# A fused attention block: one middle stage ahead of the first batch, weights loaded by first use, and a new slot table for the steps around it

## Chip, cores and metric

One Trainium2 chip, one NeuronCore. The time is device microseconds of one execution, and the figure compared is the median over several executions.

## The reference, cut to what matters

Two cross-attention layers over the same context, with an MLP between them. There are 32 batches of 56 queries and 1500 keys, of width 256.

```python
# layer 0: 16 heads of 16
q = layer_norm(x) @ q_w + q_b;  k = ctx @ k_w + k_b;  v = ctx @ v_w + v_b
hidden = x + softmax(q k^T / sqrt(16)) v @ cproj_w + cproj_b
h = hidden + gelu(layer_norm(hidden) @ fc_w + fc_b) @ proj_w + proj_b        # inner width 1024
# layer 1: 32 query heads of 8, 8 key heads, a mask of 56 x 1500 added to the scores of each batch
q = h @ Wq + bq;  k = ctx @ Wk + bk;  v = ctx @ Wv + bv
a = softmax(q k^T / sqrt(8) + mask) v @ Wo + bo
out = layer_norm(a + h) * gamma + beta
```

## The kernel before, in words

The program has two blocks that run one after the other. `attention0` (lines 92 to 608) does layer 0's attention and leaves its sums in memory. `fused1` (from line 611) does all the rest, and the change touches it alone.

**Units, slots, pairs.** In `fused1` a batch has 4 units of 8 query heads, a unit has 4 slots, and 2 batches make a pair, so a pair has 32 slots (`at` = 0 to 31). All engines walk the same list of slots (`slots`, L739), each in its own program order. In a slot TensorE does, in this order: three row-maximum matmuls for a unit ahead (`max_scores`, L1237, 6 slots ahead; three PSUM banks `mx`), three tiles of exp scores (`exp_scores`, L1249: one mask matmul L1261 and two products L1264 each), the slot's side step or steps in the one PSUM bank `pj`, and in even slots the probabilities times the values of half a unit (`use_probs`, L1277, "PV"). VectorE reduces the three `mx` banks with the mask added (L1075). At each unit's fourth part, in the slots 1, 5, 9, ... of a pair, it also splits the maxima in three bf16 parts (`split_max`, L1080). ScalarE does the exponentials (L962).

**Side steps.** Keys and values of a later batch are projected in three chunks (`project_kv`, L1292, copied out by ScalarE L969) and the values transposed in three (`transpose_values`, L1303). The *middle* of a pair of batches takes layer 0's sums to layer 1's queries in nine steps: `sums`, `o_t`, `cproj`, `y_t`, `fc0`, `fc1`, `proj`, `x_t`, `q`. The *last* stage takes layer 1's sums to the output: `sums`, `o_t`, `oproj`. The tables KV_AT, T_AT, MID, MID_FIRST and LAST (L630 to L634) give each step its slot. VectorE's part of a step stands one to four slots behind it (L1190 to L1216): `hidden`, `inverse_root` and `normalize_rows` 1, 2 and 3 slots behind `cproj`; GELU's argument and product 2 and 4 behind each `fc`; `add_mlp` 1 behind `proj`; `split_queries` 1 behind `q`; `final_rows`, `inverse_root` and `store_rows` 1, 2 and 3 behind `oproj`. `pj` is one bank, so `bank_free` (L1230) makes each side step wait until the step ahead of it has been read out.

**Queues.** SyncE issues nearly every load in order (L804 to L842). For each unit it sends 12 DMAs of key rows (L793), 2 of query rows (L797) and 2 of mask rows (L802). It waits for the unit four back to be scored first, since there are four stacks. It also stores the 12 parts of a pair's queries to memory (`store_queries`, L773), from where L797 reads them. GpSimd splits the mask (`split_mask`, L856, its first instruction L860) and the keys (`split_keys`, L874) of each batch in bf16 parts.

**The front.** The list of slots starts two batches ahead, so 32 slots run ahead of the first exp tile. Before, those do the middles of pair 0 and pair 1 whole (MID_FIRST, and the same 15 slots on), the projections of batches 0 and 1 and the transposes of batch 0. ScalarE first issues 16 loads of constant rows and 18 of weights (L938 to L945), then waits for all 18 weights, those of the last stage included:

```python
            act.wait_ge(s_weights, 16 * len(weights))
            act.wait_ge(s_mid_w, 16 * len(mid_weights))
```

GpSimd (L915) and VectorE (L1061) wait for the same 18. A middle in steady state is done for pair p + 2 during pair p.

## Time and profile before

| what | value |
|---|---|
| median of 3 runs | 3267.21 us (3261.82 to 3268.68) |
| the profiled execution's own time | 3276.05 us |
| its span | 3274.3 us, 106480 instructions |
| mean granted TensorE clock | 0.977 |
| `attention0` | to about 1418 us of the span |
| front of `fused1` | 1420.0 to 1554.0 us |
| 16 pairs of batches | 1554.0 to 3258.4 us (start of the last slot's exp tiles) |
| tail | to 3274.3 us |

A row's engine is PE (TensorE), PEld (its weight loads), DVE (VectorE), ACT (ScalarE), POOL (GpSimd) or SP (SyncE); a name with q is that engine's queue issuing DMAs. L1075 is line 1075 of the kernel before. Times are us from the span's start unless a row says ns. A row of busy time gives the stretch, its length, the busy time and count of PE, PEld, DVE, ACT and POOL, the granted TensorE clock, the busy share of the DMA engines and GB/s. In brackets stands how long the engine sat idle before the group, and what ended that.

### The profile page before, as it was taken

The numbers are of one execution on the slowest core, as the hardware profiler recorded it, in microseconds if no ns is written. First come the engines' busy times: TensorE is split into PE (matmuls) and PEld (weight loads), VectorE is DVE, ScalarE is ACT, GpSimd is POOL, SyncE is SP. The second block draws the span as 40 slices with busy tenths as digits, with TensorE's granted clock in tenths as the row PEclk, the third lists the DMA queues.
The fourth block names the chain that finished last, engine by engine and source line by source line (L and its number), as shares of the span: only waits on it lengthen the run. The fifth ranks groups of instructions, "written<-read, shape, count | busy, mean of one in ns | idle before, by whom it ended". The sixth has DMA issues, their size and how long they took to land.

```text
span 3274.3 us, 106480 instructions
## 1 busy us (share of the span) xinstructions
PE 3060.4 (93%) x43936; PEld 1924.9 (59%) x43936; DVE 2138.1 (65%) x5540; ACT 1541.3 (47%) x3537; POOL 1521.4 (46%) x1442
## 2 busy tenths in 40 slices
PE   5999999999999999946999999999999999999998
PEld 2566656666666666623566666666666666666655
DVE  3555555555555554424777887788778887888785
ACT  0333333333333333321655565555555555565555
POOL 3555555555554554406335463545254535453540
PEclk9999999999999999967999999999999999999999
DMA  7767767777777777642333333333333333333331
GB/s 152 168 150 169 170 159 160 167 162 164 168 170 157 171 170 164 128 121 55 99 90 105 97 103 96 105 93 103 94 106 93 106 92 106 96 106 97 94 77 34
DMA packets 325226, 402.31 MB, mean 123 GB/s; under 512 B 214940, under 2 KB 227996, under 8 KB 324744
## 3 DMA queue, kind: packets, MB, share of 16 engines
q1 hardware_dynamic: 302112, 387.36, 48.8%
q10 hardware_dynamic: 22632, 8.16, 1.4%
q8 instruction: 348, 5.70, 0.8%
q14 instruction: 134, 1.10, 0.1%
HBM read 149.98 MB, written 16.52 MB: 51 GB/s over the span
## 4 chain that ended last, share of the span: by engine, by line
PE 41%; DVE 12%; SPq 1%; issue 1%; ACTq 1%; DMA 0%; ACT 0%; POOL 0%; DVEq 0%
PE a_pv L1286 8%; DVE a_mx L1075 8%; PE a_ex L1261 8%; PE a_mx L1245 7%; PE a_ex L1264 7%; PE a_pj L1298 5%; PE a_pj L1328 3%; PE a_pj L1335 2%; PE a_pj L1316 1%; DVE a_pair_max L1075 1%; DVE a_act_t L1133 1%; PE a_ex L1273 1%; ACTq L945 1%; DVE a_square L1121 1%; PE a_pj L1308 1%
## 5 line engine op out<-in xcount | busy, mean ns | idle before, releaser
L1075 DVE CUSTOM_DVE_ANT_0 a_mx<-a_mx,a_mask_f 128x500 f32<-128x500 f32 x1536 | 1000.4, 708 | 326.3 <-PE a_mx L1245 324.5
L962 ACT ACTIVATE a_probs<-a_ex 128x448 f32<-128x448 f32 x1536 | 724.4, 545 | 488.1 <-PE a_ex L1264 486.6
L447 DVE TENSOR_REDUCE a_neg_max<-a_mx 128x1 f32<-128x1500 f32 x256 | 440.3, 1720 | 426.0 <-PE a_mx L482 426.0
L1264 PE MATMUL a_ex<-a_stack_q,a_stack_k 112*128 112x224 bf16 (+1 forms) x3072 | 551.6, 260 | 0.0
L1261 PE MATMUL a_ex<-a_i,a_stack_m 120*128 120x448 bf16 x1536 | 548.0, 357 | 0.0
L343 ACT ACTIVATE a_probs<-a_ex 128x448 f32<-128x448 f32 x768 | 362.9, 549 | 383.2 <-PE a_ex L494 383.2
L860 POOL TENSOR_SCALAR a_mask_f<-a_mask_f 128x1500 f32<-128x1500 f32 x32 | 127.8, 3994 | 697.4 <-DMA a_mask_f<-in_amask 676.6
L536 PE MATMUL a_pj<-a_w_sb,a_ctxt 128*128 128x256 f32 (+1 forms) x1536 | 391.7, 398 | 11.2 <-issue 7.2
L275 POOL CAST a_k_parts<-a_k 128x512 bf16<-128x512 f32 (+1 forms) x192 | 115.1, 599 | 597.8 <-DVE a_k L425 597.8
L1264 PEld LDWEIGHTS a_ex<-a_stack_q,a_stack_k 112*128 112x128 bf16 (+1 forms) x3072 | 302.0, 98 | 144.6 <-issue 1.3
L553 PE MATMUL a_pj<-a_ctxt,a_w_sb 128*128 128x512 f32 (+1 forms) x768 | 376.4, 613 | 9.9 <-DVE a_k L425 8.6
L1245 PE MATMUL a_mx<-a_stack_k,a_stack_q 48*128 48x500 bf16 x1536 | 342.4, 382 | 34.2 <-DVE a_pair_max L1075 32.9
L1286 PE MATMUL a_pv<-a_probs,a_v_sb 128*9 128x112 f32 x12288 | 349.4, 260 | 0.0
L536 PEld LDWEIGHTS a_pj<-a_w_sb,a_ctxt 128*128 128x128 f32 (+1 forms) x1536 | 276.6, 190 | 97.0 <-ACT a_v_sb L322 30.4
L1286 PEld LDWEIGHTS a_pv<-a_probs,a_v_sb 128*9 128x9 f32 x12288 | 283.7, 91 | 28.2 <-issue 10.8
L322 ACT COPY a_v_sb<-a_pj 128x512 f32<-128x512 f32 x192 | 112.5, 586 | 377.0 <-PE a_pj L536 377.0
L425 DVE SCALAR_TENSOR_TENSOR a_k<-a_pj,a_bk_sb,a_kmask 128x512 f32<-128x512 f32 (+1 forms) x192 | 141.8, 738 | 188.9 <-PE a_pj L553 164.8
L1261 PEld LDWEIGHTS a_ex<-a_i,a_stack_m 120*128 120x128 bf16 x1536 | 149.3, 97 | 189.1 <-issue 167.4
L494 PEld LDWEIGHTS a_ex<-a_stack_q,a_stack_k 100*128 100x128 bf16 x6144 | 189.1, 96 | 86.5 <-issue 70.9
L517 PE MATMUL a_pv<-a_probs,a_v_sb 128*17 128x56 f32 x12288 | 211.9, 214 | 20.5 <-issue 20.4
L281 POOL TENSOR_TENSOR a_k_parts<-a_k_rest,a_k_parts 128x512 bf16<-128x512 f32 (+1 forms) x192 | 218.3, 1137 | 15.4
L277 POOL TENSOR_TENSOR a_k_rest<-a_k,a_k_parts 128x512 f32<-128x512 f32 (+1 forms) x192 | 217.5, 1133 | 15.5
(133 smaller groups left out, 3838.2 us busy)
## 6 DMA issues: line engine op xcount, KB each, us to landing
a_stack_k<-a_k_parts SPq DMA_DIRECT2D x384, 375.0 KB
a_ctxt<-in_ctx_t SPq DMA_DIRECT2D x64, 1500.0 KB, 6.5
a_stack_k<-a_mask_p SPq DMA_DIRECT2D x256, 164.1 KB
a_stack_k<-a_k_parts SPq DMA_DIRECT2D x1536, 23.4 KB
a_mask_f<-in_amask SPq DMA_DIRECT2D x64, 328.1 KB
q_stack<-a_q_parts SPq DMA_DIRECT2D x378, 28.0 KB, 2.0
a_kmask<-in_kmask SPq DMA_DIRECT2D x32, 187.5 KB, 7.5
a_stack_q<-q_stack SPq DMA_DIRECT2D x64, 84.0 KB
```

The costliest lines, as they stand in the source:

```text
L277: nc.gpsimd.tensor_tensor(rest, src, dst[:, 0], ALU.subtract).then_inc(s_kp, 1)
L281: nc.gpsimd.tensor_tensor(dst[:, 2], rest, dst[:, 1], ALU.subtract).then_inc(s_kp, 1)
L343: nc.scalar.activation(probs[(3 * ss + j) % NP][:], ex[j][:, 0:COLS], ACT.Exp).then_inc(s_exp, 1)
L447: nc.vector.tensor_reduce(neg_max[w % 2][:, pair:pair + 1], mx[:, :, 0:CH], AX.XY, ALU.max, negate=True).then_inc(s_mxd, 1)
L536: mm = nc.tensor.matmul(pj[0:rows, t * D:(t + 1) * D], ctxt[(b + 1) % 2][:, kt, at:at + rows], w_sb[:, kt, 1, :], start=(kt == 0), stop=(k ...
L553: mm = nc.tensor.matmul(pj[:, 0:size], w_sb[:, kt, 0, m:m + 128], ctxt[b % 2][:, kt, chunk(n % 3)], start=(kt == 0), stop=(kt == KT - 1))
L962: nc.scalar.activation(probs[t % NP][:], ex[slot % 3][:, 0:COLS], ACT.Exp).then_inc(s_exp, 1)
L1075: nc.vector.tensor_tensor_reduce(out=mx[j][:, 0:CH], in0=mx[j][:, 0:CH], in1=mask_f[x][:, c * CH:(c + 1) * CH], scale=1.0, scalar=-3.40282 ...
L1245: nc.tensor.matmul(mx[j][:, 0:CH], stack_q[s][rows, 2 * pair:2 * pair + 2, :], stack_k[s][rows, pair // 2, c * CH:(c + 1) * CH], start=Tru ...
L1261: nc.tensor.matmul(dst[:, 0:COLS], stack_m[n % 2][0:ROWS_MASK, keys], i2[0:ROWS_MASK, :], start=True, stop=False, skip_group_check=True)
L1264: mm = nc.tensor.matmul(dst[:, g * 4 * LQ:(g + 1) * 4 * LQ], stack_k[s][0:ROWS_EXP[g], g, keys], stack_q[s][0:ROWS_EXP[g], 4 * g:4 * g + 4 ...
L1286: mm = nc.tensor.matmul(pv[32 * j:32 * j + VW, 0:2 * LQ], v_sb[n % 2][0:rows, slot, 2 * (w % UB) + j // 2, :], probs[(SLOTS * w + slot) % ...
```

## The change

The tables: each side step gets a slot of its own, the first four steps of a middle are done for pair p + 2 late in pair p (negative MID) and the other five for pair p + 1 early in pair p. Ahead of the first exp tile stand the middle of pair 0 whole and the first four steps of pair 1. The weights are cut in three lists with a semaphore each, and every user waits for its own list. SyncE loads the middle's inputs and the small weights ahead of the first context. In the front, SyncE and ScalarE share the first units' key rows and the first queries' stores. SyncE stores the next pair's queries at the start of the pair's second batch, not of its first. GpSimd waits for those queries ahead of its mask split in the second batch, and its order of small steps changes. ScalarE's copies of projections and values come behind its middle steps. Left out here: further waits on `s_mlp_w` and `s_last_w` at each user, and the loops that call the new functions.

```diff
-    KV_AT = ({0: 0, 3: 1, 7: 2}, {1: 0, 3: 1, 5: 2})
-    T_AT = ({11: 0, 12: 1, 14: 2}, {6: 0, 7: 1, 10: 2})
-    MID = {"sums": 1, "o_t": 4, "cproj": 9, "y_t": 13, "fc0": 18, "fc1": 20, "proj": 25, "x_t": 28, "q": 30}
-    MID_FIRST = {"sums": 1, "o_t": 2, "cproj": 3, "y_t": 6, "fc0": 7, "fc1": 8, "proj": 12, "x_t": 13, "q": 14}
-    LAST = {"sums": 5, "o_t": 8, "oproj": 15}
+    KV_AT = {0: 0, 1: 1, 2: 2, 21: 0, 23: 1, 24: 2}
+    KV_FIRST = {1: (0, 0), 3: (0, 1), 5: (0, 2), 11: (1, 0), 15: (1, 1), 16: (1, 2)}
+    T_AT = {5: 0, 9: 1, 10: 2, 27: 0, 28: 1, 30: 2}
+    T_FIRST = {18: 0, 19: 1, 20: 2}
+    MID = {"sums": -13, "o_t": -10, "cproj": -7, "y_t": -3, "fc0": 6, "fc1": 8, "proj": 13, "x_t": 15, "q": 17}
+    MID_FIRST = {"sums": 0, "o_t": 2, "cproj": 4, "y_t": 6, "fc0": 7, "fc1": 8, "proj": 12, "x_t": 13, "q": 14}
+    LAST = {"sums": 3, "o_t": 7, "oproj": 11}
...
         def middles(p, stage, at):
-            if p < 0:
-                return tuple(m for m in range(2) if MID_FIRST[stage] + 15 * m == at)
-            return (p + 2,) if MID[stage] == at and p + 2 < PAIRS else ()
+            ahead, when = (2, MID[stage] + 32) if MID[stage] < 0 else (1, MID[stage])
+            first = (0,) if p < 0 and MID_FIRST[stage] == at else ()
+            return first + ((p + ahead,) if when == at and 1 <= p + ahead < PAIRS else ())
+
+        def projections(b, at):
+            if b < 0:
+                return (KV_FIRST[at],) if at in KV_FIRST else ()
+            return ((b + 2, KV_AT[at]),) if at in KV_AT and b + 2 < B else ()
+
+        def transposes(b, at):
+            if b < 0:
+                return ((0, T_FIRST[at]),) if at in T_FIRST else ()
+            return ((b + 1, T_AT[at]),) if at in T_AT and b + 1 < B else ()
...
+        mlp_weights = [(bp[:], row(d["bp"], D)), (bf[:], d["bf"][:]),
                        (wf[:], d["wf"].rearrange("(k p) n -> p k n", p=128)),
                        (wp[:], d["wp"].rearrange("(k p) n -> p k n", p=128)), (bq[:], d["bq"][:]),
-                       (wq[:], d["wq"].rearrange("(k p) n -> p k n", p=128)), (gather1[:], d["gather1"][:]),
-                       (bv1[:], d["bv1"][:]), (wo[:], d["wo"].rearrange("(k p) n -> p k n", p=128)),
-                       (bo[:], row(d["bo"], D)), (ga[:], row(d["gamma"], D)), (be[:], row(d["beta"], D))]
+                       (wq[:], d["wq"].rearrange("(k p) n -> p k n", p=128)), (i2[:], d["i2"][:])]
+        last_weights = [(gather1[:], d["gather1"][:]), (bv1[:], d["bv1"][:]),
+                        (wo[:], d["wo"].rearrange("(k p) n -> p k n", p=128)), (bo[:], row(d["bo"], D)),
+                        (ga[:], row(d["gamma"], D)), (be[:], row(d["beta"], D))]
...
+        def store_queries(eng, p, tiles):
+            x = p % 2
+            eng.wait_ge(s_qs, p + 1)
+            for m in tiles:
+                for r in range(6):
+                    eng.dma_start(q_rows[m, :, r, :, p * S:(p + 1) * S],
+                                  q_parts[x][:, Q_PART[r], m, :]).then_inc(s_qst[x], 16)
+
+        def load_keys(eng, w, groups):
+            s, u, n = w % 4, w % UB, w // UB
+            eng.wait_ge(s_kp, 8 * (n + 1))
+            wait(eng, s_scored, SLOTS * (w - 3))
+            for g in groups:
+                first = PROD[g].start
+                for r in range(6):
+                    eng.dma_start(stack_k[s][first + r:first + 48:6, g, 0:LK],
+                                  k_parts[n % 2][16 * u + g:16 * u + 16:2, K_PART[r], :]).then_inc(s_stack[s], 16)
...
-            load_ctx(0, 0)
+            load_middle(0)
             sp.wait_ge(s_base, BASES)
             for dst, src in weights:
                 sp.dma_start(dst, src).then_inc(s_weights, 16)
-            for p in range(2):
-                load_middle(p)
+            load_ctx(0, 0)
             load_mask(0, 0)
...
+            load_middle(1)
             sp.wait_ge(s_init, MEMSETS)
             sp.wait_ge(s_rows, 16 * 24)
 
-            for b in range(-2, B):
+            for w in range(2):
+                load_keys(sp, w, range(1))
+            store_queries(sp, 0, range(1))
+            for w in range(2):
+                load_rows(w)
+            for b in range(-1, B):
                 p = b // 2
                 for u in range(UB):
                     w = UB * b + u
-                    if u == 0 and b % 2 == 0 and p >= 0 and p + 1 < PAIRS:
-                        store_queries(p + 1)
                     if u == 0 and batch_in(b + 3) and b + 3 >= 2:
                         wait(sp, s_kd, NCH * (b + 2))
                         load_ctx(b + 3, (b + 3) % 2)
-                    if b == -2 and u == 3:
-                        store_queries(0)
-                    if unit_in(w + 4):
-                        load_stack(w + 4)
+                    if u == 0 and b % 2 == 1 and p >= 0 and p + 1 < PAIRS:
+                        store_queries(sp, p + 1, range(KT))
+                    if 2 <= w + 4 < NU:
+                        load_keys(sp, w + 4, range(HK))
+                        load_rows(w + 4)
...
+            bias_x(0)
+            split_mask(0)
             for b in range(-2, B):
                 p = b // 2
                 if b % 2 == 0 and p >= 1:
                     bias_out(p - 1)
-                if batch_in(b + 1):
+                if b % 2 == 1 and 1 <= p + 1 < PAIRS:
+                    pool.wait_ge(s_qs, p + 2)
+                if b >= 0 and batch_in(b + 1):
                     split_mask(b + 1)
-                if b % 2 == 0 and p >= 0 and p + 2 < PAIRS:
+                if b % 2 == 0 and p + 1 < PAIRS:
+                    bias_residual(p + 1)
+                if b % 2 == 0 and p + 2 < PAIRS:
                     bias_x(p + 2)
+                if batch_in(b + 2):
+                    split_keys(b + 2)
                 if b % 2 == 1 and p >= 1:
                     scale_y(p - 1)
-                if batch_in(b + 2):
-                    split_keys(b + 2)
-                if b % 2 == 0:
-                    for m in ((0, 1) if p < 0 else (p + 2,)):
-                        if m < PAIRS:
-                            bias_residual(m)
...
+            for dst, src in mid_weights:
+                act.dma_start(dst, src).then_inc(s_mid_w, 16)
+            for dst, src in mlp_weights:
+                act.dma_start(dst, src).then_inc(s_mlp_w, 16)
             for x in range(4):
                 for g in range(HK):
                     act.dma_start(stack_k[x][NEG[g], g, 0:LK], d["ones"][0:3]).then_inc(s_rows, 16)
                     pad = PAD[g].stop - PAD[g].start
                     act.dma_start(stack_k[x][PAD[g], g, 0:LK], d["ones"][4:5].to_broadcast([pad, LK])).then_inc(s_rows, 16)
-            for dst, src in mid_weights:
-                act.dma_start(dst, src).then_inc(s_mid_w, 16)
+            for dst, src in last_weights:
+                act.dma_start(dst, src).then_inc(s_last_w, 16)
...
+                if p < 0 and at == MID_FIRST["q"] + 1:
+                    store_queries(act, 0, range(1, KT))
+                for n, c in projections(b, at):
+                    copy_kv(n, c)
+                for n, c in transposes(b, at):
+                    copy_values(n, c)
+                if p < 0 and at == MID_FIRST["proj"]:
+                    load_keys(act, 0, range(1, HK))
+                if p < 0 and at == max(KV_FIRST) + 1:
+                    load_keys(act, 1, range(1, HK))
...
-            dve.wait_ge(s_mid_w, 16 * len(mid_weights))
```

## Rows read from the trace of the kernel before

**Rows 1.** The page: busy us, share of the span, instructions

```profile
PE 3060.4 (93%) x43936; PEld 1924.9 (59%) x43936; DVE 2138.1 (65%) x5540; ACT 1541.3 (47%) x3537; POOL 1521.4 (46%) x1442
```

**Rows 2.** Stretches: us, busy PE PEld DVE ACT POOL, PEclk, DMA, GB/s

```profile
1420.00:1457.00 37.00, 3.75 (x4) 1.17 (x4) 4.76 (x13) 0.27 (x1) 0.77 (x7) 0.55 1.00 258
...
1526.00:1554.00 28.00, 17.71 (x56) 8.13 (x54) 18.07 (x56) 4.00 (x11) 21.93 (x16) 0.62 0.27 68
```

**Rows 3.** Timeline of the front: start us, us, engine line op out<-in xcount

```profile
1443.63 0.45 ACTq L945 DMA_DIRECT2D a_be<-in_L_xattn_beta  x1
...
1456.73 0.69 ACT L969 ACTIVATE a_kv<-a_pj,a_bkv 128x512 f32<-128x512 f32 x1 [39.10 <-DMA a_be<-in_L_xattn_beta]
...
1460.23 0.61 PE L1322 MATMUL a_pj<-a_ident,a_o_n 112*128 112x112 f32 x2 [1.00 <-DVE a_o_n L1101]
...
1477.88 2.04 PE L1335 MATMUL a_pj<-a_y_t,a_wf 128*128 128x112 f32 x16 [0.75 <-ACT a_kv L969]
1477.89 1.43 POOL L880 CAST a_k_parts<-a_kv 64x1500 bf16<-64x1500 f32 x1 [19.70 <-ACT a_kv L969]
...
1489.25 6.48 PE L1328 MATMUL a_pj<-a_wp,a_act_t 128*112 128x256 f32 x16 [6.12 <-DVE a_act_t L1139]
...
1498.41 0.33 DVE L1161 TENSOR_SCALAR a_q<-a_pj,a_bq 128x112 f32<-128x112 f32 x1 [2.21 <-PE a_pj L1335]
...
1500.23 0.39 DVE L1169 TENSOR_TENSOR a_q_parts<-a_q_rest,a_q_parts 128x224 bf16<-128x224 f32 x1
```

**Rows 4.** Timeline of TensorE in the front: first row-maximum matmuls, first exp tile

```profile
1525.87 0.59 PE L1245 MATMUL a_mx<-a_stack_k,a_stack_q 48*128 48x500 bf16 x3
...
1553.98 0.55 PE L1261 MATMUL a_ex<-a_i,a_stack_m 120*128 120x448 bf16 x1
```

**Rows 5.** Busy time over 13 pairs of batches, then over the next pair

```profile
1661.85:3069.65 1407.80, 1373.17 (x17265) 862.03 (x17265) 1123.20 (x3668) 826.38 (x1963) 662.18 (x507) 1.00 0.37 99
3069.65:3171.30 101.65, 98.26 (x1256) 57.93 (x1255) 79.76 (x262) 58.06 (x134) 48.14 (x37) 0.98 0.33 83
```

**Rows 6.** Busy time in single slots of one pair of batches, same columns

```profile
2350.39:2354.51 4.12, 3.87 (x65) 2.47 (x64) 3.87 (x15) 1.93 (x5) 0.00 (x0) 1.00 0.15 36
2362.91:2365.98 3.07, 3.07 (x62) 1.99 (x61) 2.80 (x9) 1.67 (x4) 0.00 (x0) 1.00 0.20 37
...
2400.80:2405.43 4.63, 3.61 (x69) 2.40 (x69) 2.40 (x8) 2.40 (x6) 0.86 (x2) 1.00 0.44 104
2410.97:2413.26 2.29, 2.04 (x14) 1.06 (x13) 2.22 (x9) 1.42 (x3) 0.00 (x0) 1.00 0.14 33
```

**Rows 7.** The chain of waits in order of time: start us, us, what

```profile
1571.11 1.27 PE a_pv L1286 x48
...
1609.67 1.73 PE a_pj L1298 x4
```

**Rows 8.** Timeline of VectorE: inverse root, first and last instruction

```profile
2349.87 0.15 DVE L1112 TENSOR_SCALAR a_scaled<-a_aggr 112x1 f32<-112x1 f32 x1
...
2351.88 0.21 DVE L1123 TENSOR_SCALAR a_rstd<-a_square,a_rstd 112x1 f32<-112x1 f32 x1
```

**Rows 9.** Timeline of VectorE: the maxima's split, first and last; a GELU step

```profile
2384.76 0.17 DVE L1083 TENSOR_REDUCE a_neg<-a_pair_max 128x4 f32<-128x12 f32 x1
...
2385.63 0.17 DVE L1095 TENSOR_REDUCE a_neg_parts<-a_neg 128x4 bf16<-128x12 f32 x1
...
2389.05 1.14 DVE L1133 SCALAR_TENSOR_TENSOR a_act_t<-a_act_t,a_fx 128x448 f32<-128x448 f32 x1
```

**Rows 10.** The line that normalizes: duration ns min/median/max, first and last start

```profile
L1127 DVE TENSOR_SCALAR a_y<-a_h,a_aggr,a_rstd x16: 409/1947/3586, 1723.5 to 3269.9; 112x256 f32<-112x256 f32 x16
```

**Rows 11.** Timeline of SyncE's queue in one pair

```profile
2323.22 8.84 SPq L778 DMA_DIRECT2D q_stack<-a_q_parts  x12
...
2332.80 8.98 SPq L793 DMA_DIRECT2D a_stack_k<-a_k_parts  x12
```

**Rows 12.** Timeline of TensorE's weight loads in the same pair

```profile
2344.26 0.11 PEld L1245 LDWEIGHTS a_mx<-a_stack_k,a_stack_q 48*128 48x128 bf16 x3 [0.52 <-DMA a_stack_q<-q_stack]
```

46 lines of the change are left out of this document (16 added, 30 removed).

## The prediction

> **What bounds the kernel now.** I read the page first: TensorE is busy for 93% of the span and no other engine for over 65% [rows 1]. Then I read the busy time by stretches, because that share is an average. Two stages inside `fused1` differ. Over 13 whole pairs of batches TensorE is busy for 1373.2 of 1407.8 us, and a pair takes 1407.8 / 13 = 108.3 us [rows 5]. Ahead of the first exp tile (1420 to 1554, 134 us) it is mostly idle: 3.75 of the first 37 us, at a granted clock of 0.55, and 17.7 of the last 28 at 0.62 [rows 2]. So the timeline of the front and the slots of one pair are what to read.
>
> In the front, ScalarE's first copy starts at 1456.73 after 39.10 us of idle time that ended with the landing of `be`, which only the last stage uses; `be` was issued at 1443.63 [rows 3]. From there one chain runs through every engine: fc0 starts at 1477.88, proj at 1489.25, and the queries' last split ends at 1500.62. GpSimd's split of the first keys begins at 1477.89 [rows 3]. The second middle stands behind this, mixed with the first units. The first maxima start at 1525.87 and the first exp tile at 1553.98 [rows 4].
>
> In a pair, an even slot without a side step takes 3.07 us, all of it TensorE's [rows 6]. PV is 1.27 and a key chunk 1.73 [rows 7]. The rest of a slot is therefore 1.80. But an odd slot with nothing takes 2.29, in which VectorE is busy for 2.22 [rows 6]: the next maxima wait for their banks to be reduced. **So the rule is:** an even slot is 3.07 plus its step; an odd slot is 1.80 plus its step, though at least 2.29. Half a microsecond of side step is free in an odd slot.
>
> **The front, part by part.** The sum is made against the profiled execution (3276.05 us), 8.8 above the median.
> - *Weights by first use.* ScalarE no longer waits for `be`, but it issues as many DMAs ahead of its first copy. I take its start at 1444.5, just behind where the last issue stands now [rows 3]. Context 0 is now behind the small weights on SyncE; both queues share 258 GB/s [rows 2], so I take 1440 for its landing. The copy starts 12 us earlier. Bounds: 6 (a late context) and 16.
> - *One middle, its steps between batch 0's chunks.* From ScalarE's first copy to fc0 it is 21.2 us today [rows 3]. Two things leave this stretch. `sums` and its division are done ahead of the context's landing: 2.8 us, from 1457.5, behind the copy, to o_t's transposes at 1460.23 [rows 3]. And the third chunk (3.5 us at half clock, twice 1.73 [rows 7]) runs beside VectorE's normalizing and not behind it. So fc0 comes 14.9 us behind 1444.5, at about 1460. From fc0 to the last split it is 22.7 us [rows 3], unchanged, since batch 1's first chunk fits in the 6.12 us that TensorE waits ahead of proj [rows 3]. Queries at 1482.5, 18 earlier. The waits added at fc0, `bias_fc` and `bias_residual` cost nothing, since every load of today's front has landed by 1456.7, when the last of them, `be`, releases ScalarE; if the MLP's weights land behind 1460, each us is one us.
> - *Key split.* GpSimd starts it with the third chunk's copy, now at about 1458 and not at 1477.89 [rows 3], 24 us ahead of the queries. It costs nothing under that cover. GpSimd does the mask split of batch 0 ahead of it, and SyncE's first key rows are queued behind it.
> - *Behind the queries.* 12 stores are now 6 on each of two queues: 8.84 / 2 = 4.4 us [rows 11]. SyncE's half of the key rows of two units goes out before that, ScalarE's half of unit 0 behind tanh and of unit 1 behind its last chunk (4.5 us each by the 8.98 for 12 [rows 11]). TensorE's path is longer: behind the queries stand two chunks (7 at half clock), ScalarE's 12 issues that its copies are queued behind (9), three transposes and three steps of middle 1 (4.5): 20.5 us, while the query and mask rows land by about 1493. The first maxima start at about 1503, against 1525.87. The second middle's MLP has left the front.
> - *To the first exp tile.* Six slots of reductions (2 us each [rows 6]), hidden (1.2), an inverse root (2.2 [rows 8]), a split of maxima (1.0 [rows 9]), 0.8 of latencies: about 17 us on VectorE. First exp tile at 1520, **34 us earlier**. Bounds 24 and 42.
>
> **The pairs, by the rule.** The old table has empty odd slots 27, 29 and 31; the new one only 31. I add all 32 slots, with 1.73 for a chunk [rows 7] and the other steps scaled from it by their columns (fc 1.8 each, proj 3.4, the last stage's sums 1.5, all others under 1): 105.8 us for the old table and 105.5 for the new one, 0.3 gained. What the rule leaves out are VectorE's arrears. Old: slot 12 takes 4.12 where 3.07 and a transpose (0.4) make 3.5, after an inverse root in slot 11; slot 26 takes 4.63 where 3.6 is due [rows 6], as its transpose needs the bank that `add_mlp` reads one slot late. With smaller ones they make 2.5. The new table gives proj's reader two slots, so slot 26's 1.0 goes, and cproj's inverse root keeps its 0.7. New arrears: GELU's product and argument (1.1 to 1.5 each [rows 9]) stand in slot 10 behind short slots: VectorE owes 1.9 + 1.0 + 1.9 + 2.4 = 7.2 for slots 9 and 10, TensorE 5.9, so slot 11 loses 0.9. The queries' split (2.2 us [rows 3]) in slot 18 loses 1.0 the same way. Sum 2.6. A pair's own gain is 0.2 to nothing.
> - *SyncE's store moved.* The 12 stores (8.84 us) now stand ahead of the second batch's first unit. Today the same stores and the next unit's key rows (11 us more with query rows) end in a weight load that waited 0.52 us for `stack_q` and started just as the slot wanted it [rows 11, 12]: no margin. In the new order I count from unit 7's load (11 us), context (0.7), stores (9), unit 8's keys and queries (10.5), landing 2: done 33 to 34 us behind slot 16, wanted at 32.7. I take 0.5 us of stall a pair; bounds 0 and 2.
> - *GpSimd's wait.* In the second batch its mask split starts behind the queries' split (slot 19) and not at slot 18. Behind it stand the split of keys and `scale_y`; they end near slot 28, needed by SyncE from slot 32. Cost nothing while that lead of 4 slots stands; without it, each us is one us of stall. ScalarE's copies, now behind its middle steps, cost nothing while it is busy for 1.4 of 2.3 us in an odd slot [rows 6]; in slot 9 up to 0.5, which I leave to the bounds.
> - *`store_rows` moved from slot 18 to 14.* Its median is 1.95 us and its longest 3.59, against 0.41 alone [rows 10], where GpSimd's mask instruction runs. At slot 14 GpSimd is idle: 0.35 us a pair back. The Trainium skill, SBUF — State Buffer, "Who interferes with whom", puts this down to a port pair that VectorE and GpSimd lock for a whole instruction; by that rule `normalize_rows` of the middle, now in slot 28 near the end of GpSimd's work, could wait for a whole `scale_y` instruction, which speaks against the change.
>
> So a pair comes to 108.3 + 0.4, in bounds -0.6 and +1.7: +5 over 13 pairs. The second middle is not gone but moved: the pair at 3069.65 has none today (101.65 us [rows 5]) and will have fc0 to q of pair 15: a full pair less sums, o_t, cproj (0.3 + 0.2 + 0.4) and the inverse root's 0.7, so about 106.5: +5. Pairs 0 and 15: nothing. **Sum: -34 + 5 + 5 = -24**: 3252 for a profiled execution, 3243 for the median.
>
> **Rivals.**
> 1. *The arrears shrink* and a pair gains 0.6 us. For: slot 26 and `store_rows` are real losses. Against: slots 11 and 18. -34 - 8 + 4 = -38: 3229.
> 2. *Stack 8 comes late* by 1.5 us in each pair. For: no margin today. Against: the even batch gets its margin back. -24 + 15 = -9, and with the later start of the next units 3250 to 3262.
> 3. *The front gains little*: ScalarE's issues or the contexts' landing hold it to 1452, and GpSimd's key split then sets the queries' rows: gain 20. 3257.
> 4. *Slower.* SyncE's queue becomes the bound of the second batch: the mechanism of 2, where every later load of that batch is issued late too. It is in the 15 pairs with a store; it decides from 24 / 15 = 1.6 us a pair above my 0.5. At 3 us: 3243 + 38 = 3281. Against: SyncE waits today for scores ahead of most units.
> 5. *Port rule*: `normalize_rows` waits 0.7 us in each pair and VectorE has arrears there: +10, 3253. The rows show such waits at slot 18 only [rows 10].
>
> **How the numbers follow.** Forecast with its small errors 0.57, rival 1 0.13, rival 2 0.10, rival 3 0.07, rival 4 0.06, rival 5 0.07. A measurement tells 0.2%, 6.5 us, from no change. Below 3260.7 lie the forecast, 1, 5 and most of 2 and 3: faster 0.86; the same 0.08; slower 0.06. The range goes from rival 1 with a front of 40 (3223) to rival 2 with a front of 30 (3263).
>
> **What would show it.** ScalarE's first copy near 1445 and not behind `be`; the queries' split near 1483; the first maxima near 1503, the first exp tile near 1520. Slots 27 and 29 at 2.3 with a side step in them, 26 at 3.2, 11 at 3.5. `store_rows` at 0.41 us. A weight load of slot 26 that waits for `stack_q` by over 1 us would be rival 2 or 4. A first exp tile behind 1535, or pairs above 110 us, would make the prediction wrong.

## The result and the profile after

The kernel after takes **3219.83 us** (median of 4 runs, 3218.57 to 3222.97) where the kernel before, beside it, takes 3267.94 us (4 runs, 3261.82 to 3273.12). The ratio is 0.9855, with a 95% interval of 0.9843 to 0.9868. The forecast was 3243.0, with a range down to 3223. So the change gained twice the 24 us forecast, and the time lies 3 us below the range's lower end. The profiled execution took 3220.42 us.

The page's first part, to read beside [rows 1] (busy us, share of the span, instructions):

```profile
PE 3049.8 (95%) x43936; PEld 1918.9 (60%) x43936; DVE 2083.0 (65%) x5540; ACT 1536.7 (48%) x3537; POOL 1505.5 (47%) x1442
```

The windows after answer to [rows 2, 5]: the first 37 us of the front, its last 28 us, 13 whole pairs, and pair 14.

```profile
core 0: us, PE busy (x) PEld busy (x) DVE busy (x) ACT busy (x) POOL busy (x), PEclk, DMA share, GB/s
1412.00:1449.00 37.00, 13.96 (x41) 7.87 (x41) 9.35 (x28) 3.41 (x7) 15.48 (x17) 0.64 0.96 255
1483.00:1511.00 28.00, 18.57 (x50) 6.38 (x51) 17.52 (x60) 3.22 (x9) 22.21 (x18) 0.50 0.55 172
1618.10:3009.96 1391.86, 1374.36 (x17265) 860.62 (x17265) 1075.18 (x3667) 822.50 (x1963) 647.99 (x507) 1.00 0.37 100
3009.96:3115.74 105.78, 103.70 (x1314) 64.31 (x1313) 79.17 (x268) 62.13 (x147) 49.22 (x38) 1.00 0.32 84
```

TensorE now has 13.96 us of work in the first 37 us, against 3.75. The 13 pairs take 1391.86 us against 1407.80: 107.07 a pair, not 108.3. TensorE is busy for as long as before (1374.4 and 1373.2 us), so the 16 us were idle time. Pair 14 takes 105.78 us against 101.65, because the middle stage of pair 15 now stands in it.

The timeline of the front after answers to [rows 3, 4]. In order: the last weight's issue, ScalarE's first copy, fc0, GpSimd's first key split, proj, the end of the queries' split, ScalarE's and SyncE's stores, the first maxima, the first exp tile.

```profile
1431.63 1.51 ACTq L974 DMA_DIRECT2D a_be<-in_L_xattn_beta  x1
1434.63 0.69 ACT L998 ACTIVATE a_kv<-a_pj,a_bkv 128x512 f32<-128x512 f32 x1 [24.62 <-PE a_pj L1334]
1446.44 3.60 PE L1371 MATMUL a_pj<-a_y_t,a_wf 128*128 128x112 f32 x16 [1.04 <-ACT a_y_t L1022]
1452.27 1.82 POOL L903 CAST a_k_parts<-a_kv 64x1500 bf16<-64x1500 f32 x1
1461.34 1.37 PE L1364 MATMUL a_pj<-a_wp,a_act_t 128*112 128x256 f32 x4 [3.20 <-DVE a_act_t L1174]
1471.20 0.39 DVE L1205 TENSOR_TENSOR a_q_parts<-a_q_rest,a_q_parts 128x224 bf16<-128x224 f32 x1
1471.63 1.37 ACTq L778 DMA_DIRECT2D q_stack<-a_q_parts  x2
1472.04 0.59 SPq L778 DMA_DIRECT2D q_stack<-a_q_parts  x1
1492.80 0.60 PE L1281 MATMUL a_mx<-a_stack_k,a_stack_q 48*128 48x500 bf16 x2
1510.75 0.55 PE L1297 MATMUL a_ex<-a_i,a_stack_m 120*128 120x448 bf16 x1
```

ScalarE's first copy is released by TensorE's chunk, no longer by the landing of `be`. The first layer's attention, which the change leaves alone, ended earlier in this profile (last matmul over at 1409.70, against 1417.33 before). So I count the front from there: the first exp tile comes 101.05 us behind it, against 136.65, a gain of 35.6. (Eight profiles with this front, the experiments below among them, lie between 99.0 and 103.5 us; there is one profile of the front before.) The slots then take 1691.54 us from the first exp tile to the last slot, against 1704.46 (12.9 less). What follows takes 16.33 against 15.83. Together: -35.6 - 12.9 + 0.5 = -48.0, the difference of the medians (48.1).

Of the 12.9 us, the 13 whole pairs give 15.9 and pairs 0 and 15 give 1.1; pair 14 takes 4.1 back.

### The profile page after: what moved, and what is told of

Same layout as the page of the kernel before. It is cut to its first block, busy times and chain, and to the rows that moved or that the text cites. A ratio compares the mean times of both kernels' runs of the same rounds, so it can differ in the third digit from the quotient of the medians.

```text
span 3218.6 us, 106574 instructions
## 1 busy us (share of the span) xinstructions
PE 3049.8 (95%) x43936; PEld 1918.9 (60%) x43936; DVE 2083.0 (65%) x5540; ACT 1536.7 (48%) x3537; POOL 1505.5 (47%) x1442
## 4 chain that ended last, share of the span: by engine, by line
PE 43%; DVE 12%; issue 1%; DMA 0%; ACT 0%; ACTq 0%; SPq 0%; POOL 0%; DVEq 0%
PE a_pv L1322 9%; PE a_ex L1297 8%; DVE a_mx L1110 8%; PE a_mx L1281 7%; PE a_ex L1300 7%; PE a_pj L1334 5%; PE a_pj L1364 3%; PE a_pj L1371 2%; PE a_pj L1352 1%; DVE a_pair_max L1110 1%; PE a_pj L1344 1%; PE a_ex L1309 1%; DVE a_square L1156 1%; DVE a_rstd L1158 0%; DMA a_ctxt<-in_ctx_t 0%
## 5 line engine op out<-in xcount | busy, mean ns | idle before, releaser
L1281 PE MATMUL a_mx<-a_stack_k,a_stack_q 48*128 48x500 bf16 x1536 | 355.0, 383 | 29.3 <-DVE a_pair_max L1110 23.1
```

The costliest lines, as they stand in the source:

```text
L1281: nc.tensor.matmul(mx[j][:, 0:CH], stack_q[s][rows, 2 * pair:2 * pair + 2, :], stack_k[s][rows, pair // 2, c * CH:(c + 1) * CH], start=Tru ...
```

## The experiments

Times of the experiments are on several chips, so each has its ratio to the kernel before on the same chip. What an edit does to a pair is read from its trace: the mean of pairs 1 to 13 (108.29 before, 107.07 after), and the mean of single slots (from the first exp matmul of a slot to the next).

### The kernel after again

> The kernel after, unchanged, beside the three that follow. The first layer's attention, which the change leaves alone, ended anywhere between 1404 and 1419 us in the profiles so far. Expected: 3217 to 3224 us, and if that stage is what varies, 1691 to 1692 us from the first exp tile to the last slot, whatever the whole time.

3217.51 us, ratio 0.9853 (0.9832 to 0.9875). The slots took 1689.99 us, 1.5 less than in the first profile and just outside what was expected; pair 15 accounts for it (85.08 against 86.55). A pair was 107.07 us again, to 0.01. The last matmul of the first layer ended at 1407.92. In the profiles of all these kernels it lies between 1403.9 and 1419.5: **a stage that no edit touches moves the time of one execution by up to 15 us**, so differences under 5 us are read from pairs, which repeat to 0.01 us here, and not from the time. The front repeats less well (101.05 and 103.46 us), and a difference in it is compared with the 4.4 us that its eight profiles spread over.

### GpSimd beside GELU

```diff
+                if b >= 0 and b % 2 == 0 and p + 1 < PAIRS:
+                    pool.wait_ge(s_fw, 2 * (p + 1) + 1)
                 if batch_in(b + 2):
                     split_keys(b + 2)
```

> The kernel after, with GpSimd's split of the even batch's keys held back until VectorE has normalised the rows of the middle stage, so that it runs beside GELU's steps in slots 9 to 12 instead of ahead of them in slots 6 to 9. VectorE's work, its order and its slots stay as they are. Theory (shared port: in the kernel before, GELU's steps took 1.2 to 1.5 us because GpSimd worked beside them, and 0.62 us after because it did not): GELU's two kinds of steps go back to about 1.2 and 1.5 us where GpSimd splits beside them, slot 11 loses about 0.9 us, and a pair gets 0.5 to 1.2 us longer: 3228 to 3238 us. Rival (the new slots alone give the gain, whoever works beside them): the steps may get longer, but the time stays within 3 us of 3220. Second rival (GELU's steps depend on their own operands only): they stay at 0.62 us.

3247.36 us, ratio 0.9932 (0.9912 to 0.9952): 25 us slower than the kernel after, and a pair at 108.95 us. Slot 11 grew from 2.67 to 4.20 us, slot 12 from 3.06 to 3.42, and no other slot by over 0.05. The groups of GELU's two steps (duration in ns: least, median, longest), first before, then after:

```profile
L1133 DVE SCALAR_TENSOR_TENSOR a_act_t<-a_act_t,a_fx x32: 624/1550/1851, 1481.7 to 3038.7; 128x448 f32<-128x448 f32 x32
L1139 DVE SCALAR_TENSOR_TENSOR a_act_t<-a_act_t,a_fx x32: 617/1221/1574, 1486.1 to 3044.0; 128x448 f32<-128x448 f32 x32
```

```profile
L1168 DVE SCALAR_TENSOR_TENSOR a_act_t<-a_act_t,a_fx x32: 612/621/1874, 1451.8 to 3049.1; 128x448 f32<-128x448 f32 x32
L1174 DVE SCALAR_TENSOR_TENSOR a_act_t<-a_act_t,a_fx x32: 616/622/1848, 1457.9 to 3054.0; 128x448 f32<-128x448 f32 x32
```

These are the groups of the kernel before and of the kernel after, without the edit. The timeline of slot 10 of pair 7, with the edit (each line: start, duration, engine, operation):

```profile
2312.04 3.70 POOL L911 TENSOR_TENSOR a_k_parts<-a_split_rest,a_k_parts 64x500 bf16<-64x500 f32 x3
2313.15 1.59 DVE L1176 SCALAR_TENSOR_TENSOR a_act_t<-a_act_t,a_fx 128x448 f32<-128x448 f32 x1
2314.67 1.55 DVE L1170 SCALAR_TENSOR_TENSOR a_act_t<-a_act_t,a_fx 128x448 f32<-128x448 f32 x1
```

The same slot after, where GpSimd's last instruction (L911) is over by 2294.7:

```profile
2293.54 1.13 POOL L911 TENSOR_TENSOR a_k_parts<-a_split_rest,a_k_parts 64x500 bf16<-64x500 f32 x1
...
2299.05 0.62 DVE L1174 SCALAR_TENSOR_TENSOR a_act_t<-a_act_t,a_fx 128x448 f32<-128x448 f32 x1
2299.59 0.62 DVE L1168 SCALAR_TENSOR_TENSOR a_act_t<-a_act_t,a_fx 128x448 f32<-128x448 f32 x1
```

The same two instructions take 0.62 us alone and 1.55 to 1.59 beside GpSimd's three subtractions, the last of which grows too (1.51 us, where one takes 1.13). Only the two steps of slot 10 meet GpSimd with this edit; those of slots 8 and 12 keep their 0.62. The rival, that only the new slots give the gain, is out: VectorE's slots were the same in both kernels. The loss of a pair (1.9 us) is larger than the 0.5 to 1.2 expected.

### GpSimd's new wait taken away

```diff
-                if b % 2 == 1 and 1 <= p + 1 < PAIRS:
-                    pool.wait_ge(s_qs, p + 2)
```

> The kernel after without GpSimd's wait for the queries' split: GpSimd starts the odd batch's mask split as soon as its mask is there, and VectorE's split of the queries in slots 17 to 19 runs beside it. Theory (shared port): the four subtractions of the split get longer by 0.2 to 0.5 us each, the queries' split ends about 1 us later, slots 19 to 20 lose 0.3 to 0.9 us more and the time is 3224 to 3234 us. Rival (the wait is worth nothing, since the mask split would fall elsewhere or the queries' split has slack): within 2 us of 3220. If GELU's steps stay clear of GpSimd, slots 10 to 12 do not change under either.

3281.82 us, ratio 1.0047 (1.0029 to 1.0064): **without this one wait the change would have been slower than the kernel before.** A pair takes 111.93 us, 4.9 more than after; slot 19 grew from 3.38 to 5.99 and slot 20 from 3.06 to 5.30. The slots from 10 to 12 did not move. The timeline where GpSimd's mask split meets the split of the queries:

```profile
2360.33 0.32 DVE L1197 TENSOR_SCALAR a_q_parts<-a_pj,a_bq 128x112 bf16<-128x112 f32 x1
2360.43 3.62 POOL L889 TENSOR_TENSOR a_split_rest<-a_mask_f,a_stack_m 56x500 f32<-56x500 f32 x3
2360.69 1.12 DVE L1200 TENSOR_TENSOR a_q_rest<-a_q,a_q_parts 128x224 f32<-128x224 f32 x1
2361.73 1.32 DVE L1201 TENSOR_TENSOR a_q_parts<-a_q,a_q_parts 128x224 bf16<-128x224 f32 x1
2363.09 1.21 DVE L1203 TENSOR_TENSOR a_q_parts<-a_q_rest,a_q_parts 128x224 bf16<-128x224 f32 x1
...
2366.81 0.55 PE L1295 MATMUL a_ex<-a_i,a_stack_m 120*128 120x448 bf16 x1
```

Three subtractions of 0.39 us each (after, L1202 to L1205; there are three, not the four expected) take 3.65 us together, each about as long as one of GpSimd's instructions. The next exp tile then starts at 2366.81, 6.08 us behind that of slot 19, and its first matmul takes 0.55 us, where it took 0.36 in slot 19. The granted clock says why; the windows view of slots 20 and 21:

```profile
2366.81:2376.03 9.22, 9.22 (x78) 4.61 (x77) 4.89 (x20) 3.66 (x8) 2.17 (x2) 0.69 0.27 66
```

It is 0.69 there, between its two levels of 1.2 and 2.4 GHz, and TensorE is busy throughout; just before, from 2362.8 to 2365.0, it had nothing to do. (Over the 13 pairs this gap is between 1.4 and 2.7 us; the kernel after has none above 1.2 us there.) The theory named the right instructions and priced them at a fifth: it took 0.3 to 0.9 us a pair, and it left out the clock, which slot 20 shows to cost about as much again as the wait.

### The transpose back behind proj

```diff
-    T_AT = {5: 0, 9: 1, 10: 2, 27: 0, 28: 1, 30: 2}
+    T_AT = {5: 0, 9: 1, 14: 2, 27: 0, 28: 1, 30: 2}
```

> The kernel after with TensorE's last transpose of a middle stage put in slot 14, directly behind the projection, as the kernel before had it in slot 26, instead of in slot 10 of the schedule's other order. It has to wait for VectorE's sum of the projection. Theory (the stall of slot 26 before, 1.35 us, was this wait, and the change took it away): slot 14 gets 1.0 to 1.4 us longer, the pair 0.8 to 1.4 us, the time 3232 to 3240 us. Rival (the stall came from VectorE's arrears and not from the transpose's place): slot 14 gets only the transpose's own 0.3 to 0.4 us that slot 10 gives up, and the time stays within 3 us of 3220.

3242.83 us, ratio 0.9913 (0.9893 to 0.9932); a pair 108.94 us, 1.87 more, which is above the 0.8 to 1.4 expected. Slot 14 takes 5.21 us instead of 3.20. The timeline of that slot names the wait, and VectorE's earlier work (the last stage's root, L1158) is why it is longer than the 1.0 us of slot 26 [rows 6]:

```profile
2333.62 0.21 DVE L1158 TENSOR_SCALAR a_rstd<-a_square,a_rstd 112x1 f32<-112x1 f32 x1
...
2335.74 0.42 DVE L1187 SCALAR_TENSOR_TENSOR a_out<-a_pj,a_hid_b 112x256 f32<-112x256 f32 x1
...
2336.22 0.46 PE L1344 MATMUL a_pj<-a_ident,a_kv 64*128 64x64 f32 x4 [1.37 <-DVE a_out L1187]
```

The theory holds: the wait for the sum is back. It is 1.37 of the slot's 2.0 us, and the transposes' own time about 0.4; the rest was not traced.

### The root one slot later

```diff
-                for m in middles(p, "cproj", at - 2):
-                    inverse_root(aggr, rstd, L0.eps)
                 for m in middles(p, "cproj", at - 3):
+                    inverse_root(aggr, rstd, L0.eps)
                     normalize_rows(y_n, hid, aggr, rstd, s_yn)
```

> The kernel after with the inverse root of the middle stage's normalisation issued in the same slot as the normalisation that uses it, one slot later than now. Theory (slots 27 and 28 together lose 0.86 us because the root holds VectorE for 2 us in one slot while the maxima of the next score tiles wait): with the root a slot later the loss is smaller by 0.3 to 0.5 us a pair, the time 3213 to 3216 us. Rival (the root's length decides, not its slot): the same loss a slot later, within 2 us of 3220. Second rival: the normalised rows come late for the transposes of slot 30 and the time is 3224 to 3235 us.

3214.39 us, ratio 0.9828 (0.9810 to 0.9847), which would fit the theory, but the trace does not: a pair is 107.09 us, as before the edit. Slot 28 fell from 4.13 to 3.45 and slot 29 rose from 2.19 to 2.91. The first rival holds: the loss is only moved. The median is 3 to 5 us below those of the kernel after, and their intervals overlap. What the profile has less of lies where the edit does not reach: in this profile the last matmul of the first layer ended at 1404.4, 5.3 us earlier than in that of after, and pair 15 took 83.92 us, not 86.55.

### The steps of the next pair earlier

```diff
-    KV_AT = {0: 0, 1: 1, 2: 2, 21: 0, 23: 1, 24: 2}
+    KV_AT = {0: 0, 1: 1, 2: 2, 23: 0, 25: 1, 26: 2}
-    MID = {"sums": -13, "o_t": -10, "cproj": -7, ...
+    MID = {"sums": -13, "o_t": -11, "cproj": -10, ...
```

> The kernel after with the next pair's first steps moved: the transposes of o_t from slot 22 to 21, the projection c from slot 25 to 22, and the second batch's three key chunks from slots 21, 23 and 24 to 23, 25 and 26. The inverse root then stands in slot 24, between two odd slots with a chunk, and not in slot 27. Theory (the 0.86 us lost in slots 27 and 28 come from 2 us of root in a place where TensorE's slots leave VectorE no time): slots 27 and 28 lose nothing, slots 24 to 26 lose at most 0.4, a pair 106.5 us, the time 3210 to 3215 us. Rival (the third chunk, two slots later, makes GpSimd's split of the keys late for SyncE): the wait moves to slots 32 and on, and the time is 3225 to 3250 us.

3227.8 us, ratio 0.9880 (0.9857 to 0.9903); a pair 107.69 us. The theory is right in its first half alone, and the rival's wait did not come. Slots 27 and 28 lose nothing now (2.28 and 3.45 us), so 0.86 us a pair was the root's price in its old place. But slot 23 takes 4.69 us where 3.53 are due: its key chunk has to wait for the bank that VectorE's sum `hid` still reads.

```profile
2342.93 1.98 PE L1334 MATMUL a_pj<-a_ctxt,a_w_sb 128*128 128x512 f32 x4 [0.91 <-DVE a_hid L1180]
```

### Four more stores ahead of unit 8

```diff
-                for r in range(6):
-                    eng.dma_start(q_rows[m, :, r, :, p * S:(p + 1) * S],
-                                  q_parts[x][:, Q_PART[r], m, :]).then_inc(s_qst[x], 16)
+                for r in (0, 1, 2, 3, 4, 5, 6, 7):
+                    eng.dma_start((q_rows if r < 6 else d["q_more"])[m, :, r % 6, :, p * S:(p + 1) * S],
+                                  q_parts[x][:, Q_PART[r % 6], m, :]).then_inc(s_qst[x], 16)
```

(The waits for the stores count up to 256 instead of 192; that part of the edit and the second tensor are left out here.)

> The kernel after with four more query stores in each pair, 16 instead of 12 (two of the six row groups of each tile go to a second scratch tensor too, which nothing reads). They stand in SyncE's queue ahead of unit 8's key and query rows. Theory (SyncE has about 1 us in hand at slot 26, as the rows of unit 8 are issued by 2345.5 and land about 2 us later, while slot 26 begins at 2349.7): four stores of 0.74 us add 3.0 us, slot 26 waits for stack_q by 1 to 2.5 us in each pair, and the time is 3238 to 3260 us, more if the granted clock falls behind the wait. Rival (the rows are issued early enough and SyncE's queue has 3 us or more in hand): within 3 us of 3220, and the wait for the rows stays at nothing.

3225.69 us, ratio 0.9885 (0.9862 to 0.9909); a pair 107.84 us, 0.77 more on average. The time lies between what the theory and its rival expect. The loss is not spread evenly: slots 25 and 26 together take 5.86 us in six of the 15 pairs, as without the edit, 6.0 to 6.9 in seven, and 9.68 and 9.25 in pairs 3 and 8. In pair 3 the weight load of the maxima shows rival 2 of the prediction:

```profile
1923.64 0.92 SPq L816 DMA_DIRECT2D a_stack_q<-q_stack  x2
...
1927.12 0.11 PEld L1281 LDWEIGHTS a_mx<-a_stack_k,a_stack_q 48*128 48x128 bf16 x3 [2.62 <-DMA a_stack_q<-q_stack]
```

So the mechanism that I feared is real, but the kernel after has more in hand than the 1 us that I read: in 13 of 15 pairs 3 us more of stores cost 1.0 us at most. The two others pay twice, for the wait and for the clock behind it. In pair 3 TensorE stands idle for 2.2 us and slot 25 takes 4.94 us instead of 2.66. Slot 26 then takes 4.75 instead of 3.20, with TensorE busy throughout and a granted clock of 0.64:

```profile
1927.65:1932.40 4.75, 4.75 (x66) 2.93 (x65) 2.90 (x9) 2.24 (x5) 4.54 (x5) 0.64 0.17 43
```

Pair 8 shows the same with a gap of 1.8 us (4.59 us for slot 26, at 0.66).

### The weights in three lists, in the kernel before

```diff
+            for dst, src in mid_weights:
+                act.dma_start(dst, src).then_inc(s_mid_w, 16)
+            for dst, src in mlp_weights:
+                act.dma_start(dst, src).then_inc(s_mlp_w, 16)
...
-            for dst, src in mid_weights:
-                act.dma_start(dst, src).then_inc(s_mid_w, 16)
+            for dst, src in last_weights:
+                act.dma_start(dst, src).then_inc(s_last_w, 16)
```

(and a wait for its own list ahead of each first use.)

> The kernel before with one part of the change alone: the weights in three lists by first use, each with its own semaphore, the middle stage's list first in ScalarE's queue. Both middle stages stay in front, and the table of slots is the old one. Theory (ScalarE's first copy waited for the landing of the last list, 39.4 us behind the last matmul of the first layer, where the kernel after needs 24.9): the first copy comes 12 to 15 us earlier, everything in front moves with it, and the time is 3268 - 13 = 3253 to 3257 us, with the pairs at 108.3 us as before. Rival (the front is bound by its chain through two middle stages and GpSimd, not by the weights): under 4 us of gain.

3248.87 us, ratio 0.9949 (0.9930 to 0.9968). The first copy starts 21.3 us behind the last matmul of the first layer (1419.46), not 39.4, and waits for TensorE:

```profile
1440.80 0.69 ACT L978 ACTIVATE a_kv<-a_pj,a_bkv 128x512 f32<-128x512 f32 x1 [21.02 <-PE a_pj L1309]
```

The first exp tile comes 119.6 us behind it, not 136.65, and the pairs stay at 108.29. The theory holds, and the time is below the 3253 to 3257 expected. **Put into the kernel before by itself, the order of the weights gives 17 of the front's 35.6 us**; the other 18.6 come with the second middle's departure and the new order of the steps, which no run took apart. These are one profile each.

### All weights awaited, in the kernel after

```diff
             act.wait_ge(s_mid_w, 16 * len(mid_weights))
+            act.wait_ge(s_mlp_w, 16 * len(mlp_weights))
+            act.wait_ge(s_last_w, 16 * len(last_weights))
```

> The kernel after, with ScalarE waiting ahead of its first copy for all three lists of weights, as the kernel before did, and nothing else changed. The weights in three lists gave the kernel before 17 us. Theory (in the kernel after, too, its front's chain begins with ScalarE's first copy): be was issued last at 1431.6 and lands about 13 us later as before, so the first copy comes at about 1445 and not at 1434.6, the first exp tile 8 to 11 us later, the time 3226 to 3231 us. Rival (the front after is bound by what comes later: the queries' stores, the key rows, GpSimd): the first exp tile moves by less than 4 us.

3223.75 us, ratio 0.9872 (0.9849 to 0.9894). The first copy waits for `be` again, 33.05 us behind the last matmul (24.9 and 26.4 in the two profiles of the kernel after), and the first exp tile stands at 107.6 us (101.0 and 103.5). So 6.6 to 8 us of delay at the copy become 4 to 6.5 at the exp tile, between what the theory (8 to 11) and its rival (under 4) expect. The chain does begin with ScalarE's first copy. The delay there is smaller than expected in part because `be` landed 11.7 us behind its issue (1430.68) and not 13; where the rest of it is lost on the way to the exp tile was not traced. The edit takes back only the wait and leaves the new order of issue, so its 4 to 6.5 us are not the 17 of the run above with the sign turned.

```profile
1442.40 0.69 ACT L1000 ACTIVATE a_kv<-a_pj,a_bkv 128x512 f32<-128x512 f32 x1 [32.74 <-DMA a_be<-in_L_xattn_beta]
```

### The front's stores and first key rows on SyncE alone

```diff
+            store_queries(sp, 0, range(KT))
             for w in range(2):
-                load_keys(sp, w, range(1))
-            store_queries(sp, 0, range(1))
-            for w in range(2):
+                load_keys(sp, w, range(HK))
                 load_rows(w)
...
-                    store_queries(act, 0, range(1, KT))
-                    load_keys(act, 0, range(1, HK))
-                    load_keys(act, 1, range(1, HK))
```

> The kernel after with the front's 12 query stores and the key rows of the first two units all on SyncE, the stores first, instead of shared with ScalarE. Theory (the share saves half of the stores' 8.8 us, and ScalarE's part of the key rows): the rows of unit 0 are complete later by 4.4 us of stores and 2.6 us of key rows, and the first maxima and first exp tile come 4 to 8 us later: 3224 to 3228 us. Rival (the 6 issues that ScalarE has ahead of its copies cost what the share saves): within 2 us of 3220.

3211.48 us, ratio 0.9826 (0.9805 to 0.9847), and both expectations are wrong: the front gets **shorter**, 96.9 us, against 99.0 to 103.5 in the eight profiles with the front of after. The pairs stay at 107.07. The stretch from the end of the queries' last split to the first maxima shows it most clearly: 18.2 us, against 21.2 to 22.4 in the same eight profiles. ScalarE's timeline in the kernel after shows what its share costs: 4.0 us of stores right ahead of the next chunk's copy (which waited for nothing else), and 4.13 us of key rows behind the chunk after it, right ahead of a copy of values. The first 4.25 us of key rows cost nothing: the copy of x_t behind them waited for TensorE until 1467.70.

```profile
1463.31 4.25 ACTq L788 DMA_DIRECT2D a_stack_k<-a_k_parts  x6
1467.73 0.34 ACT L1062 COPY a_x_t<-a_pj 128x224 f32<-128x224 f32 x1 [8.59 <-PE a_pj L1358]
...
1475.64 0.69 ACT L998 ACTIVATE a_kv<-a_pj,a_bkv 128x512 f32<-128x512 f32 x1 [7.56 <-issue]
1479.96 4.13 ACTq L788 DMA_DIRECT2D a_stack_k<-a_k_parts  x6
```

With the edit the first maxima do wait for the rows, which SyncE issues by 1490.9, but TensorE is there much earlier:

```profile
1489.95 0.92 SPq L816 DMA_DIRECT2D a_stack_q<-q_stack  x2
...
1492.25 0.13 PEld L1274 LDWEIGHTS a_mx<-a_stack_k,a_stack_q 48*128 48x128 bf16 x3 [6.47 <-DMA a_stack_q<-q_stack]
```

In the kernel after SyncE issued unit 0's query and mask rows from 1477.2 to 1479.8, and the first maxima at 1492.80 did not wait for them: TensorE came late, behind ScalarE's copies.

### The rounded copies of the queries on ScalarE

```diff
+                for m in range(KT):
+                    nc.scalar.activation(q_parts[p % 2][:, 0, m, :], pj[:, m * S:(m + 1) * S], ACT.Identity,
+                                         bias=bqs[:, m:m + 1], scale=ly.scale).then_inc(s_q32, 1)
...
-                dve.wait_ge(s_qp, p + 1)
+                dve.wait_ge(s_q32, 4 * p + KT)
...
-                    nc.vector.tensor_scalar(parts[:, 0, m, :], src[:, m, :], bq[:, m:m + 1], ly.scale, ALU.add,
-                                            ALU.mult).then_inc(s_q32, 1)
```

(`bqs` is the bias times the scale, made once by ScalarE; that part of the edit, and its waits, are left out here.)

> The kernel after with the first part of the query split (the two rounded copies of the projected queries, 0.32 us each) made by ScalarE in slot 17 instead of by VectorE in slot 18. Theory (slot 19 loses 0.84 us because VectorE has 2.2 us of split in slot 18 and no time for it): with 0.65 us less the loss is 0.2 to 0.4 us, a pair 106.4 to 106.6 us, and the time 3209 to 3214 us. Rival (VectorE's split now waits for ScalarE, which stands behind the exp tiles of slot 17, and the bank is given back later): the pair stays at 107.0 us or gets longer.

3209.01 us, ratio 0.9820 (0.9800 to 0.9840); a pair 106.60 us, 0.47 less. Slot 19 takes 2.90 us, not 3.38: of the 0.84 that it lost, 0.36 are left. The theory holds.

### The two together

> The kernel after with two changes that each did well alone: the front's stores and first key rows on SyncE alone, and the rounded copies of the queries made by ScalarE. The first shortened the stretch from the queries' split to the first maxima by 3 us, the second a pair by 0.47 us. Theory (they act in different places and add): first exp tile 92 to 95 us behind the last matmul of the first layer, pairs of 106.6 us, 3202 to 3208 us. Rival (ScalarE's rounded copies and SyncE's stores meet in the front): the front keeps 97 us, 3209 us.

3202.27 us (3197.32 to 3206.13), ratio **0.9801** (0.9787 to 0.9814): the fastest of all, 64 us below the kernel before and 17 below the change. Both edits keep their gain: from the queries' split to the first maxima it is 18.3 us again, and 13 pairs take 1385.49 us, 106.58 each. The first exp tile comes 93.8 us behind the last matmul of the first layer. That is 3.2 less than with SyncE's edit alone, and it comes from ahead of proj, where no edit differs but the granted clock does (1.00 between ScalarE's first copy and fc0, where it was 0.76); so that part is not the edits' own.

```profile
1609.12:2994.61 1385.49, 1369.32 (x17265) 859.28 (x17265) 1068.94 (x3641) 830.27 (x1989) 647.88 (x507) 1.00 0.37 101
```

## Why the prediction was right in the front and wrong in the pairs

**The front.** Forecast -34, measured -35.6 (bounds 24 and 42). Against the last matmul of the first layer the landmarks moved, in us: first copy 39.4 to 24.9 (14.5 earlier, forecast 12), fc0 60.6 to 36.7 (24 earlier, forecast 18; the way from there to the last split is 2.4 longer than before, where I had it unchanged), the end of the last split 83.3 to 61.9 (21 earlier, forecast 18), the first maxima 108.5 to 83.1 (25 earlier, forecast 23). The parts are not all as good as their sum, and fc0's 24 is luck of the clock. From ScalarE's first copy to fc0 this profile has a granted clock of 0.93, where I reckoned with half clock for the chunk there. The second profile of the same kernel has 0.50:

```profile
1434.63:1446.44 11.81, 5.92 (x16) 2.56 (x17) 3.91 (x13) 3.41 (x7) 11.51 (x8) 0.93 1.06 244
1434.34:1449.53 15.19, 10.68 (x17) 4.19 (x18) 3.58 (x13) 3.41 (x7) 14.13 (x10) 0.50 0.96 231
```

In that one fc0 comes 19 us earlier than before and the last split 22.5 us behind it, both close to the forecast (18 and 22.7); its exp tile is 33 us earlier. One reason in the forecast was incomplete: I counted ScalarE's 12 issues as 9 us of a longer path and did not ask whether SyncE alone would be quicker; it is, by 3 us from the queries' split to the first maxima and by at least 2 at the exp tile.

**The second middle moved.** Forecast +5 in pair 14, measured +4.1.

**The table of slots.** The rule gave 105.5 us and arrears come on top. The two that remain are sized well: slot 19 loses 0.84 us (forecast 1.0, with the cause named) and slots 27 and 28 lose 0.86 (forecast 0.7 for the root). So the arrears went from 2.5 us to 1.7, where I had 2.6. Slot 26's stall is gone (3.20 us), and putting the transpose back behind proj brings it back.

**The step that failed** is the sentence in which VectorE "owes 7.2" for slots 9 and 10, "so slot 11 loses 0.9". It measured nothing: slot 11 takes 2.67 us, its 1.80 and its step, with TensorE busy throughout and VectorE with time to spare. Slots 11 and 19 of pair 7 after:

```profile
2300.07:2302.73 2.66, 2.66 (x17) 1.54 (x17) 2.17 (x8) 1.87 (x4) 0.00 (x0) 1.00 0.43 127
2325.48:2328.86 3.38, 3.10 (x21) 1.94 (x21) 3.35 (x10) 1.42 (x3) 2.15 (x1) 1.00 0.48 114
```

GELU's steps were priced at 1.1 to 1.5 us each [rows 9], from slots of the kernel before in which GpSimd splits a mask or keys. In the new slots GpSimd has finished, and each takes 0.62: 1.2 us less for the two, which is nearly all of the debt of 1.3. Holding GpSimd there brings back both the durations and the loss. I had this mechanism in hand for `store_rows`, where I saw 0.41 against 1.95 us [rows 10] and credited 0.35, and as a rival against the change; I did not ask the same of GELU. (`store_rows` came out as forecast: 0.41 us in every pair.) The Trainium skill, SBUF — State Buffer, "Who interferes with whom", says that a VectorE instruction with two SBUF inputs contends with a GpSimd instruction that reads SBUF, and that one with at most one such input and outside the 2-port modes does not. The traces agree: beside GpSimd's first three subtractions of the mask split VectorE's subtractions went from 0.39 us to between 1.1 and 1.3, while the scaled copies from the bank kept their 0.32 beside GpSimd's cast and the first of those subtractions.

**A term of the wrong size:** the 0.5 us a pair for stack 8 measured nothing (slots 25 and 26 take 5.87 us in every whole pair), and four more stores cost 0.77 on average. The rival built on it (slower, 3281) needed 1.6 us a pair and more above that, which the unchanged queue does not reach.

**A term that I never had:** GpSimd's wait was costed only as a delay ("cost nothing"). It is what keeps the mask split off the queries' split, and is worth 4.9 us in a pair. My forecast of 1.0 for slots 18 and 19 assumed it without saying so.

The sum, term by term: 0.9 too much in slot 11, 0.5 for stack 8, 0.2 in slot 19, and 0.2 too little for the root make 1.4 of the 1.6 us by which the pair (forecast 108.7) was missed; the other 0.2 was not traced. Over 13 pairs that is 21 of the 24 us by which the whole was missed. One slip is in the forecast's own addition: a gain of 0.2 to nothing, 0.5 lost at stack 8 and 0.35 back from `store_rows` make about 108.3; 108.7 comes out only if the 0.35 is left out. With it the sum would have been about 4.5 us lower (3238), and its main step would still have failed. Rival 1, that the arrears shrink, went the right way and was too small: it had 0.6 us a pair, where 1.2 came. Rival 5, the port rule in `normalize_rows`, hardly shows: it takes 0.41 us at the median and 0.95 at its longest, and slot 28 fits the root alone, as the run with the earlier steps shows.

## What to carry to other kernels

Take the price of a VectorE instruction with two SBUF inputs from rows in which GpSimd stands still, and again from rows in which it works, and ask of every moved step which of the two it will meet; the two differed by a factor of 2 to 3.4 here. A wait that holds GpSimd until such a group is done can be worth far more than the delay that it costs. A DMA that ScalarE issues was about 0.7 us of ScalarE's own time here (six took 4.0 to 4.25): before sharing a queue, look whether ScalarE has something behind it that TensorE waits for. The front, which runs between the two levels of the clock, repeated to 4.4 us only, so one landmark of one profile proves little there.

## What the runs showed of the hardware

- Beside three GpSimd subtractions (1.13 us each alone, 3.62 us together there), VectorE's subtractions of 0.39 us took 1.12, 1.32 and 1.21. Each of VectorE's ended 0.25 us behind one of GpSimd's, as if the two engines took turns, instruction by instruction. The maxima reduction (bank and mask) kept its 0.72 us beside GpSimd's subtractions.
- In the run without GpSimd's wait, a gap of 2.2 us in TensorE's work in pair 7 was followed by matmuls of 0.55 us instead of 0.36 and a granted clock of 0.69 over the next 9 us. Slot 20 paid 2.24 us a pair for that, nearly as much as slot 19 for the wait itself (2.61). Gaps of 2.2 and 1.8 us in the run with more stores were followed by slots at 0.64 and 0.66.
- The first layer's end moved by up to 15 us between profiles of kernels that do not differ there.
- In the front, between ScalarE's first copy and fc0, the granted clock was 0.50 in some profiles and 0.93 to 1.00 in others of kernels that do not differ there, and fc0 came 3 to 6 us later with the lower one.
